# An RNN with a mixture of experts in its shadow: the recurrent step cut into two halves of the channels

## Chip, core and metric

One NeuronCore of a Trainium2 chip runs the whole kernel. The metric is device time in microseconds of one execution; the profiled execution is a further one, recorded instruction by instruction.

## The reference, cut to what matters

```python
# x: (2, 2048, 512); cond: (2, 512); Wx, Wh: 512 x 512; 8 experts of 512 hidden channels; shared branch of 1024
xw = x @ Wx + b
for t in range(2048):                       # the recurrence: 2048 dependent steps
    h = tanh(xw[:, t] + h @ Wh);  hs[:, t] = h
x1 = x + hs
shared = (silu(x1 @ w1) * (x1 @ w3)) @ w2
s = sigmoid(concat(x1, t_emb) @ router_W);  choose 2 of 8 experts by s + router_bias, gates from s
routed = sum over the two chosen e of gate_e * (gelu(x1 @ W1e[e]) @ W2e[e])
out = x1 + (shared + routed) / 3
```

Everything is float32 in and out. The kernel keeps each operand of a matmul as two float16 parts, a high and a low one, and multiplies high by high, high by low and low by high.

## The kernel before, in words

**Layout.** Channels lie on the 128 partitions in KC = 4 blocks. A *unit* is 64 time steps of both sequences, so 128 tokens; there are 32 units with recurrence. While unit n runs through its 64 steps, the engines put the other work of unit n-1 (its 128 tokens are known by then) between the steps: the shared branch, the router, the sorting of tokens into expert lists, and *tiles* of up to 128 rows for one expert. Units 0 to 4 do no tile, units 5 to 24 two each, units 25 to 31 three each. A 33rd unit without recurrence has four, and then 13 last tiles follow in a loop that the program calls the flush. Units 12 to 23 are a hardware loop, the others are written out. In units 0 to 4 the weights of the experts are split into parts as well (`act_split` L1106 on ScalarE, `split_lo` L1341 on VectorE).

**One step of the recurrence** (`pe_step` L756, `act_step` L986, `dve_sum` L1151, `dve_lo` L1157). TensorE does 16 matmuls of 32 columns with the low part of Wh and the high part of h (L761), and 16 with the high part of Wh and both parts of h (L767), all into one PSUM bank; two banks take turns. VectorE adds the three results of each output (L1154, signal `pre_ready`). ScalarE takes the tanh twice, into the high part of h (L989, signal `h_hi`, which the next step's L761 waits for) and into the history (L990, signal `h_kept`), and copies a later step's input to PSUM (L1000). VectorE subtracts to get the low part of h (L1161, signal `h_ready`), which L767 waits for. It has two waits ahead of it, for `h_hi` and `h_kept`.

```python
for j in range(KC):
    for k in range(KC):   # L761: low Wh x high h;   then wait h_ready;   L767: high Wh x both parts
        nc.tensor.matmul(zs[:, j, 0:REP * B], wpart(wh, 1, k, j * P, P), hp[:, k:k + 1, 0, :, 0]...)
```

**The work between the steps** on TensorE: XW, the input times Wx (`pe_xw` L792, 48 matmuls of 128 columns a unit); SU, the shared branch up (`pe_ups` L836, 192 of 128 columns, 24 to each of 8 blocks, two banks in turn); SD, the shared branch down (`pe_downs` L849, 24 of 512 columns); and per tile T, 4 transposes (L873), U, the expert's first product (`pe_tile_up` L884, 48 of 128 columns), and D, its second (`pe_tile_down` L895, 12 of 512 columns). There are 4 transposes each for x1 back to rows (L803) and for x (L781), and 16 small matmuls for the router. The expert of a tile is a value that TensorE's queue reads from SBUF after T (`pe_expert` L866); the addresses of U's weights and of D's moving operand depend on it. U runs over its three products in the inner loop, of which two neighbours use the same weights:

```python
THREE = ((0, 0), (0, 1), (1, 0))          # (part of the weights, part of the data)
j, r = divmod(i, KC * 3); k, tt = divmod(r, 3); q, u = THREE[tt]
nc.tensor.matmul(o[:, j * P:(j + 1) * P], we1[:, ds(e + (q * PART + k * C + j * P), P)], xgp[:, u, k, :], ...)
```

Each product's low parts are made by VectorE in one operation over 512 columns (L1249 xp, L1255 x1, L1260 x1's low part, L1284 a tile's rows, L1289 a tile's hidden values, L1296 the tile's result), those of the shared branch in operations of 128 columns (L1266, L1269, L1274).

**What sets the order.** Every engine runs its instructions in the order in which the program lists them. A planner in the kernel (`class Plan`, `plan_of` L432) fixes that order beforehand: it has a list of tasks with costs and needs, goes through the 64 steps, and puts into each step on TensorE as many whole matmuls as fit into `FILL = 0.58` of its own time units, with `STEP = 1.48` to a step, and into VectorE's and ScalarE's gaps what fits there. What doesn't fit into 64 steps all goes behind the last step. Banks: two for the recurrence, two for SU, one each for SD, for the input and the router, for U, and for T with D.

Of the kernel before, what the change touches and what calls it, by code (L numbers as in the profile page):

```python
# [38 lines left out]
def rnn_then_moe_kernel(  # L39
# [44 lines left out]
    NE = 5  # L84
    REP = 16
    ZW = (REP - 1) * B + 3 * B
    S0 = 4
    THREE = ((0, 0), (0, 1), (1, 0))
# [33 lines left out]
    with ctx:  # L122
# [15 lines left out]
        hp = sb("hp", [P, KC, 2, B, 1], f16)  # L138
# [9 lines left out]
        et = sb("et", [P, 2, P], f32)  # L148
# [62 lines left out]
        zb = [bank(f"zb{i}") for i in range(2)]  # L211
        sub = [bank(f"shared_up{i}") for i in range(2)]
        sdb = bank("shared_down")
        xb = bank("input_and_routes")
        tub = bank("tile_up")
        tdb = bank("tile_in_and_down")


        zw = [zb[i][:, 0:KC * ZW].rearrange("p (j n) -> p j n", j=KC) for i in range(2)]
        z = [zw[i][:, :, ZW - 3 * B:ZW].rearrange("p j (c b) -> p j c b", c=3) for i in range(2)]  # L220
# [25 lines left out]
        z_ready = sem("z_ready")  # L246
        seeded = sem("seeded")
        pre_ready = sem("pre_ready")
        h_kept = sem("h_kept")
        h_hi = sem("h_hi")  # L250
        h_ready = sem("h_ready")
# [51 lines left out]
        FLUSH_UP, FLUSH_DOWN = (tub, xb), (tdb, sdb)  # L303
# [4 lines left out]
        STEP = 1.48  # L308
        FILL = 0.58

        class Plan:


            def __init__(self, rnn, has_x, has_s, tiles, picks, prep):
                self.x, self.s, self.tiles, self.picks = has_x, has_s, tiles, picks
                self.last = not rnn
                self.pe = [[] for _ in range(U)]
                self.act = [[] for _ in range(U)]
                self.dve = [([], []) for _ in range(U)]
                self.sp, self.pool = [], []  # L320
# [5 lines left out]
                for k in range(tiles):  # L326
                    task("pe", ("T", k), 0.16, ("y", k - 1) if k else None, count=KC, earliest=-1.0 if k < 2 else 8.0)
                    task("act", ("xg hi", k), 0.6, ("T", k))
                    task("dve", ("xg lo", k), 0.69, ("xg hi", k))
                    task("pe", ("U", k), 0.0565, ("xg lo", k), count=JC * KC * 3)  # L330
                    task("act", ("gelu", k), 0.6, ("U", k))
                    task("act", ("hidt hi", k), 0.6, ("gelu", k))
                    task("dve", ("hidt lo", k), 0.69, ("hidt hi", k))
                    task("pe", ("D", k), 0.216, ("hidt lo", k), count=JC * 3)
                    task("dve", ("y", k), 0.75, ("D", k))
                if has_s:
                    task("dve", ("x1", 0), 0.69)
                    task("act", ("x1 hi", 0), 0.6, ("x1", 0))
                    task("dve", ("x1 lo", 0), 0.69, ("x1 hi", 0))
                    task("pe", ("ROWS", 0), 0.16, ("x1", 0), count=KC)  # L340
                    task("act", ("acc", 0), 0.6, ("ROWS", 0))
                    task("pe", ("LOG", 0), 0.03, ("x1 lo", 0), count=KC * 3 + 2)
# [7 lines left out]
                if has_x:  # L350
                    task("pe", ("XT", 0), 0.16, ("gate", RANK_LINK + 1) if has_s else None, count=KC, earliest=8.0)
                    task("act", ("xt", 0), 0.6, ("XT", 0))
                    task("act", ("xp hi", 0), 0.6, ("xt", 0))
                    task("dve", ("xp lo", 0), 0.69, ("xp hi", 0))
                    task("pe", ("XW", 0), 0.0565, ("xp lo", 0), count=JC * KC * 3)
                    for i in range(JC):
                        task("act", ("xw", i), 0.29, ("XW", 0))
                if has_s:
                    for j in range(JS):
                        task("pe", ("SD", j), 0.216, ("hid lo", j), ("acc", 0), count=3)  # L360
                    for j in range(JS):
                        task("pe", ("SU", j), 0.0565, ("x1 lo", 0), ("silu", j - 2) if j >= 2 else None, count=2 * KC * 3)
                        task("act", ("tanh", j), 0.29, ("SU", j))
                        task("dve", ("silu", j), 0.62, ("tanh", j), ("hid lo", j - 2) if j >= 2 else None)
                        task("act", ("hid hi", j), 0.3, ("silu", j))
                        task("dve", ("hid lo", j), 0.3, ("hid hi", j))
                    task("dve", ("add", 0), 0.75, ("SD", JS - 1))
                for k in range(picks):
                    for i in range(PICK_LINKS):
                        task("dve", ("pick", PICK_LINKS * k + i), 0.215,  # L370
                             ("pick", PICK_LINKS * k + i - 1) if k or i else ("gate", GATE_LINKS - 1) if has_s else None,
                             ("T", tiles + k - RING) if RING <= tiles + k < tiles + RING else None)

                end = {}

                def fits(x, on, t, limit):
                    return x[0] == on and x[4] > x[6] and x[5] <= t and all(n in end and end[n] + 0.05 <= t for n in x[3])\
                        and t + x[2] <= limit

                def run(on, t, limit, place):  # L380

                    busy = t
                    while t < limit:
                        x = next((x for x in tasks if fits(x, on, t, limit)), None)
                        if x is None:
                            t += 0.05
                            continue
                        if on == "pe":
# [6 lines left out]
                        t = busy = t + x[2]  # L395
                        if x[6] == x[4]:
                            end[x[1]] = t
                    return busy

                s = 0  # L400
                while any(x[6] < x[4] for x in tasks):
                    b, i = s * STEP, min(s, U - 1)
# [3 lines left out]
                    run("pe", b - 0.18, b - 0.18 + FILL, self.pe[i])  # L406
                    t = run("dve", b + 0.21, b + 0.72, self.dve[i][0])
                    run("act", b + (1.3 if s in prep else 0.66), b + 1.75, self.act[i])
                    run("dve", max(t, b + 0.62) + 0.2, b + (0.9 if s - 1 in prep else 1.6), self.dve[i][1])
                    s += 1  # L410
                    assert s < 999, [x for x in tasks if x[6] < x[4]]
                self.length = s
                at = sorted((t, name) for name, t in end.items())
                for t, (what, k) in at:
                    if what in ("SU", "SD", "XT"):
                        self.sp.append((min(int(t / STEP) + 1, U - 1), what, k))
                    if what in ("acc", "add"):
                        self.sp.append((min(int(t / STEP) + 1, U - 1), what, k))
                pool = [(end["pow", 0] - 3.2, "pow", 0), (end["entries", 0] - 7.0, "entries", 0)] if has_s else []
                for k in range(tiles):  # L420
                    pool.append((end["y", k - 1] + 3.0 if k else -1.0, "base", k))
                    pool.append((end["y", k], "out", k))
# [124 lines left out]
        def base_store(sp, m):  # L547
            sp.wait_ge(added, (m + 1).v())
# [5 lines left out]
        def sp_unit(sp, n, pl, further, x_next, prep=False):  # L554
            m = n - 1
            for s in range(U):
                for step, what, k in pl.sp:
# [4 lines left out]
                    if what == "SU" and (k + 2 < JS or further):  # L562
                        up_load(sp, m if k + 2 < JS else n, (k + 2) % JS)
# [109 lines left out]
        def pool_y(pool, t):  # L673
            pool.wait_ge(y_ready, (t + 1).v())
# [81 lines left out]
        def pe_step(pe, n, s):  # L756
            no, zs = step_no(n, s), zw[s % 2]
            pe.wait_ge(h_hi, (no + 1).v())
            for j in range(KC):
                for k in range(KC):  # L760
                    nc.tensor.matmul(zs[:, j, 0:REP * B], wpart(wh, 1, k, j * P, P),  # L761
                                     hp[:, k:k + 1, 0, :, 0].to_broadcast([P, REP, B]),
                                     start=(j == 0 and k == 0), stop=False, skip_group_check=True)
            pe.wait_ge(h_ready, (no + 1).v())
            for j in range(KC):
                for k in range(KC):
                    mm = nc.tensor.matmul(zs[:, j, B:B + REP * B], wpart(wh, 0, k, j * P, P),  # L767
                                          hp[:, k:k + 1, :, :, 0].to_broadcast([P, REP // 2, 2, B]),
                                          start=False, stop=(k == KC - 1), skip_group_check=True)
            mm.then_inc(z_ready, 1)  # L770

        def pe_xt(pe, n, lo, hi):

            for k in range(lo, hi):
                if k == 0:
                    pe.wait_ge(x_in[n.mod(2)], ((n.div(2) + 1) * 32).v())
                    if n.above(1):
                        pe.wait_ge(rank_used, (n - 1).v())
                    elif n.above(0):
                        pe.wait_ge(xw_ready, KC)  # L780
# [4 lines left out]
        def pe_xw(pe, n, lo, hi):  # L785
            for i in range(lo, hi):
                j, r = divmod(i, KC * 3)
                k, t = divmod(r, 3)
                q, u = THREE[t]
                if i == 0:  # L790
                    pe.wait_ge(xp_ready, (n + 1).v())
                mm = nc.tensor.matmul(xb[:, j * P:(j + 1) * P], wpart(wx, q, k, j * P, P), xp[:, u, k, :],  # L792
                                      start=(r == 0), stop=(r == KC * 3 - 1))
# [3 lines left out]
        def pe_rows(pe, m, lo, hi):  # L797
            for k in range(lo, hi):
                if k == 0:
                    pe.wait_ge(x1_ready, (m + 1).v())  # L800
                    if m.above(0):
                        pe.wait_ge(added, m.v())
# [4 lines left out]
        def pe_logits(pe, m, lo, hi, pl):  # L807
            for i in range(lo, hi):
                if i == 0:
                    pe.wait_ge(x1p_ready, (m + 1).v())  # L810
                    if pl.last:
# [602 lines left out]
```

## Time and profile before

| what | us |
|---|---|
| median of 3 runs (3438.7 to 3443.03) | 3439.42 |
| profiled execution, its own time | 3433.62 |
| its span, first to last instruction | 3431.8 |
| units 0 to 4 | 508.8 |
| units 5 to 24, two tiles each | 1955.0 |
| units 25 to 31, three tiles each (31 without XW) | 735.9 |
| 33rd unit and flush | 212.1 |

The stretches go from one unit's first tanh (L989) to the next one's. TensorE's busy time counts matmuls that are in flight, so a busy TensorE is not one at its peak; the spacing of neighbouring starts says how many it could do. The line numbers in the rows below are those of the kernel before.

### The profile page before, as it was taken

The page shows a single profiled execution, that of the slowest core. Times are in us where ns is not written, and L with a number is a line of the kernel's source. Part 1 is how long each engine was busy: PE and PEld are TensorE (multiplying, and loading weights), DVE is VectorE, ACT ScalarE, POOL GpSimd, SP SyncE. Part 2 cuts the span into 40 slices and gives each one's busy share as a digit, 9 for nine tenths or more (in the row PEclk, how much of TensorE's full clock was granted, in tenths as well). Part 3 has the DMA queues.
Part 4 walks back from the last instruction along what each step waited for, and adds up shares of the span by engine and source line. Part 5 has one row for each costly group of instructions (what it writes and reads, how often), then busy time and mean ns, then how long its engine had stood idle before and what let it go on. Part 6 is the DMA issues. An engine that isn't in the chain of part 4 may idle for free.

```text
span 3431.8 us, 186666 instructions
## 1 busy us (share of the span) xinstructions
PE 3136.9 (91%) x79752; PEld 2611.9 (76%) x79752; DVE 1445.0 (42%) x7114; ACT 1174.7 (34%) x7276; POOL 447.0 (13%) x443
## 2 busy tenths in 40 slices
PE   6788889999999999999999999999999999999976
PEld 5677677887887887777878787777787777877654
DVE  3344444444344444443444444434444434444432
ACT  4333333333333333333333333333333333333211
POOL 0000011110111111110111111101111101111233
PEclk6678889999999999999999999999999999999987
DMA  5833342233333322233333223333323233223400
GB/s 202 274 123 119 113 126 61 87 93 98 92 98 101 95 86 82 88 96 98 96 96 91 83 86 91 96 91 98 99 74 101 86 99 106 72 91 95 123 26 1
DMA packets 139537, 337.58 MB, mean 98 GB/s; under 512 B 25949, under 2 KB 25949, under 8 KB 138720
## 3 DMA queue, kind: packets, MB, share of 16 engines
q1 hardware_dynamic: 115456, 275.09, 25.7%
q0 software_dynamic: 23264, 50.52, 5.0%
q8 instruction: 644, 10.55, 1.3%
q14 instruction: 173, 1.42, 0.1%
HBM read 275.90 MB, written 60.63 MB: 98 GB/s over the span
## 4 chain that ended last, share of the span: by engine, by line
PE 82%; DMA 6%; DVE 5%; ACT 3%; issue 3%; SPq 0%; DVEq 0%; POOL 0%; POOLq 0%; ACTq 0%
PE zb L761 29%; PE zb L767 23%; PE shared_up L836 8%; PE tile_up L884 7%; PE tile_in_and_down L895 5%; DMA stream<-shared_up_parts 5%; PE shared_down L849 5%; PE input_and_routes L792 3%; ACT hp L989 3%; DVE pre L1154 2%; PE input_and_routes L884 1%; DMA shared_down_parts<-we 1%; DVE tile_room L1284 1%; PE shared_down L803 0%; PE shared_down L895 0%
## 5 line engine op out<-in xcount | busy, mean ns | idle before, releaser
L761 PEld LDWEIGHTS zb<-hp,wh 128*128 128x128 f16 x32768 | 968.8, 97 | 460.3 <-ACT hp L989 319.5
L761 PE MATMUL zb<-hp,wh 128*128 128x32 f16 x32768 | 1167.3, 178 | 161.7 <-ACT hp L989 127.2
L767 PE MATMUL zb<-hp,wh 128*128 128x32 f16 x32768 | 1140.1, 177 | 2.9 <-DVE hp L1161 1.8
L989 ACT ACTIVATE hp<-pre 128x8 f16<-128x8 f32 x2048 | 427.0, 209 | 2027.8 <-DVE pre L1154 2027.8
L767 PEld LDWEIGHTS zb<-hp,wh 128*128 128x128 f16 x32768 | 968.2, 96 | 9.3 <-DVE hp L1161 3.9
L1154 DVE TENSOR_REDUCE pre<-zb 128x8 f32<-128x24 f32 x2048 | 374.2, 183 | 951.8 <-PE zb L767 915.5
L1161 DVE TENSOR_TENSOR hp<-hist,hp 128x8 f16<-128x8 f32 x2048 | 343.8, 168 | 799.3 <-ACT hist L990 773.3
L836 PE MATMUL shared_up<-x1p,stream 128*128 128x128 f16 x6144 | 558.4, 221 | 38.3 <-DMA stream<-shared_up_parts 30.0
L836 PEld LDWEIGHTS shared_up<-x1p,stream 128*128 128x128 f16 x6144 | 411.6, 98 | 186.1 <-DMA stream<-shared_up_parts 31.9
L990 ACT ACTIVATE hist<-pre 128x8 f32<-128x8 f32 x2048 | 409.2, 200 | 0.0
L1000 ACT ACTIVATE zb<-xw 128x8 f32<-128x8 f32 x2048 | 341.2, 167 | 0.0
L884 PE MATMUL tile_up<-tile_room,we 128*128 128x128 f16 x3456 | 285.1, 226 | 25.2 <-DVE tile_room L1284 24.6
L849 PE MATMUL shared_down<-stream,hid 128*128 128x512 f16 x768 | 250.3, 392 | 13.9 <-DVE hid L1274 11.8
L895 PE MATMUL tile_in_and_down<-we,tile_room 128*128 x864 | 254.5, 377 | 3.9 <-DVE tile_room L1289 3.9
L884 PEld LDWEIGHTS tile_up<-tile_room,we 128*128 x3456 | 221.2, 100 | 45.9 <-issue 32.5
L669 POOL DMA_INDIRECT tile_room<-out,mb x78 | 80.0, 1025 | 964.5 <-DMA out<-acc 840.5
L676 POOL DMA_INDIRECT out<-tile_room,mb x78 | 85.2, 1093 | 626.4 <-DVE tile_room L1296 595.0
L627 POOL TENSOR_TENSOR pw<-base_e,nlog 128x8 f32<-128x8 f32 x32 | 54.0, 1688 | 671.4 <-ACT nlog L1036 671.4
L792 PE MATMUL input_and_routes<-xp,wx 128*128 128x128 f16 x1536 | 124.2, 223 | 8.7 <-DVE wx L1341 5.1
L636 POOL DMA_INDIRECT expert_lists<-mt,sloti x64 | 66.6, 1040 | 434.7 <-DVE sloti L1209 409.7
L792 PEld LDWEIGHTS input_and_routes<-xp,wx 128*128 128x128 f16 x1536 | 92.6, 99 | 15.9 <-issue 9.7
L658 POOL DMA_INDIRECT tile_room<-x_rows_all,mb x78 | 79.6, 1020 | 150.6 <-DMA mb<-expert_lists,first 65.1
(129 smaller groups left out, 1849.9 us busy)
## 6 DMA issues: line engine op xcount, KB each, us to landing
stream<-shared_up_parts SPq DMA_DIRECT2D x256, 512.0 KB, 3.7
stream<-shared_down_parts SPq DMA_DIRECT2D x256, 256.0 KB, 2.6
xn<-in_x SPq DMA_DIRECT2D x64, 128.0 KB
x_rows_all<-tile_room SPq DMA_DIRECT2D x4, 2048.0 KB, 9.9
tile_room<-in_L_cond_W1e SPq DMA_DIRECT2D x16, 512.0 KB, 3.8
out<-tile_room SPq DMA_DIRECT2D x4, 2048.0 KB, 13.1
x_rows_all<-acc SPq DMA_DIRECT2D x64, 128.0 KB, 2.4
out<-acc SPq DMA_DIRECT2D x64, 128.0 KB, 2.7
```

What stands on the lines that cost most here:

```text
L761: nc.tensor.matmul(zs[:, j, 0:REP * B], wpart(wh, 1, k, j * P, P), hp[:, k:k + 1, 0, :, 0].to_broadcast([P, REP, B]), start=(j == 0 and k ...
L767: mm = nc.tensor.matmul(zs[:, j, B:B + REP * B], wpart(wh, 0, k, j * P, P), hp[:, k:k + 1, :, :, 0].to_broadcast([P, REP // 2, 2, B]), sta ...
L792: mm = nc.tensor.matmul(xb[:, j * P:(j + 1) * P], wpart(wx, q, k, j * P, P), xp[:, u, k, :], start=(r == 0), stop=(r == KC * 3 - 1))
L836: mm = nc.tensor.matmul(o[:, w * P:(w + 1) * P], su[:, j % 2, w, q, k, :], x1p[:, u, k, :], start=(r == 0), stop=(r == KC * 3 - 1))
L849: mm = nc.tensor.matmul(sdb[:, :], hid[:, j, u, :], sd[:, j % 4, q, :], start=(j == 0 and i == 0), stop=(j == JS - 1 and i == 2))
L884: mm = nc.tensor.matmul(o[:, j * P:(j + 1) * P], we1[:, ds(e + (q * PART + k * C + j * P), P)], xgp[:, u, k, :], start=(r == 0), stop=(r = ...
L895: mm = nc.tensor.matmul(o[:, :], hidt[:, u, k, :], we2[:, ds(e + (q * PART + k * C), C)], start=(i == 0), stop=(i == JC * 3 - 1))
L989: nc.scalar.activation(hp[:, :, 0, :, :], pre[:, :, :, :], ACT.Tanh, scale=1.0 / WS).then_inc(h_hi, 1)
L990: nc.scalar.activation(hist[:, n.mod(2), :, :, s:s + 1], pre[:, :, :, :], ACT.Tanh, scale=1.0 / WS)\
L1000: nc.scalar.activation(z[par][:, :, 2, :], src, ACT.Copy).then_inc(seeded, 1)
L1154: nc.vector.tensor_reduce(pre[:, :, :, 0], z[s % 2].rearrange("p j c b -> p j b c"), axis=AX.X, op=ALU.add)\
L1161: nc.vector.tensor_tensor(hp[:, :, 1, :, :], hist[:, n.mod(2), :, :, s:s + 1], hp[:, :, 0, :, :], ALU.subtract)\
```

## The change

- The channels of h are cut into two halves of two blocks (`H = KC // 2`). Each half has semaphores of its own for all four signals (`z_ready`, `pre_ready`, `h_hi`, `h_ready`, and `h_kept`), its own PSUM banks (four banks for the recurrence in place of two), its own reduction, its own two tanh and its own subtraction. The copy L1000 stays one operation. `hp` gets two buffers in turn.
- TensorE does the 32 matmuls of a step in eight groups of four, ordered so that what needs only half a comes first, and half a of the result is complete after 24 matmuls.
- The other stages share the remaining four banks: SU one bank, in pairs of blocks (24 + 24 matmuls, then tanh, two products and the high and low part over 256 columns); SD one; T, router, input and XW one; U and D of a tile one. The planner lets a stage into a shared bank only when the one before it is out.
- SD and D are done in matmuls of 256 columns, twice as many. U, XW and D run over the three products in the outer loop, in the order high-high, low-high, high-low, and wait for the low part of the data only ahead of the last third. The expert's value is read a second time, after U.
- VectorE's operations of 512 columns are each cut into two of 256.
- The planner takes `STEP = 1.36`, and tries fills from 0.45 up in steps of 0.0283 until the unit's work fits into its 64 steps (a unit of it is then `max(STEP, fill + 0.83)` long); only from a fill of 0.8 on may work go behind the last step. It orders tasks by the longest path that still hangs on them.

```diff
+    THREE = ((0, 0), (1, 0), (0, 1))
+    HIGH = 2
+        zb = ctx.enter_context(nc.psum_tensor("zb", [P, 2, 2, 512], f32))
+        sub = bank("shared_up")
         sdb = bank("shared_down")
+        xb = bank("inputs_and_routes")
+        tb = bank("tile_up_and_down")
...
+            pe.wait_ge(h_hi[0], (no + 1).v())
+            low(0, 0)
+            low(1, 0)
+            pe.wait_ge(h_hi[1], (no + 1).v())
+            low(0, 1)
+            low(1, 1)
+            pe.wait_ge(h_ready[0], (no + 1).v())
+            high(0, 0)
+            pe.wait_ge(h_ready[1], (no + 1).v())
+            high(0, 1).then_inc(z_ready[0], 1)
+            high(1, 0)
+            high(1, 1).then_inc(z_ready[1], 1)
...
+            for half in range(2):
+                k = slice(H * half, H * half + H)
+                act.wait_ge(pre_ready[half], (no + 1).v())
+                nc.scalar.activation(hp[:, s % 2, k, 0, :, :], pre[:, k, :, :], ACT.Tanh, scale=1.0 / WS)\
+                  .then_inc(h_hi[half], 1)
+                nc.scalar.activation(hist[:, n.mod(2), k, :, s:s + 1], pre[:, k, :, :], ACT.Tanh, scale=1.0 / WS)\
+                  .then_inc(h_kept[half], 1)
...
+            dve.wait_ge(h_hi[half], (no + 2).v())
+            dve.wait_ge(h_kept[half], (no + 1).v())
+            nc.vector.tensor_tensor(hp[:, s % 2, k, 1, :, :], hist[:, n.mod(2), k, :, s:s + 1], hp[:, s % 2, k, 0, :, :],
+                                    ALU.subtract).then_inc(h_ready[half], 1)
...
-                j, r = divmod(i, KC * 3)
-                k, t = divmod(r, 3)
+                tt, r = divmod(i, JC * KC)
+                j, k = divmod(r, KC)
...
-        STEP = 1.48
-        FILL = 0.58
+        STEP = 1.36
+                fill = 0.45
+                while not self.place(fill):
+                    fill += 0.0283
+                step = max(STEP, fill + 0.83)
+                    if s == U and (fill < 0.8 and not self.last):
+                        return False
+                    if what == "SU" and (k + 1 < JP or further):
+                        for j in range(2 * k + 2, 2 * k + 4):
+                            up_load(sp, m if k + 1 < JP else n, j % JS)
```

## Rows read from the trace of the kernel before

**Rows 1.** The page: busy time of each engine, and the chain that ended last
```profile
PE 3136.9 (91%) x79752; PEld 2611.9 (76%) x79752; DVE 1445.0 (42%) x7114; ACT 1174.7 (34%) x7276; POOL 447.0 (13%) x443
...
PE 82%; DMA 6%; DVE 5%; ACT 3%; issue 3%; SPq 0%; DVEq 0%; POOL 0%; POOLq 0%; ACTq 0%
```

**Rows 2.** By stretch: us, busy us (count) of PE, PEld, DVE, ACT, POOL; clock; DMA
```profile
20.00:528.80 508.80, 412.00 (x11446) 358.00 (x11447) 215.92 (x979) 198.36 (x1154) 20.80 (x17) 0.74 0.47 154
528.80:2483.80 1955.00, 1869.65 (x49283) 1559.24 (x49281) 835.46 (x4271) 682.64 (x4460) 239.65 (x220) 0.99 0.31 92
2483.80:3219.70 735.90, 693.86 (x17608) 575.37 (x17606) 313.40 (x1597) 249.12 (x1574) 115.96 (x106) 0.98 0.29 90
3219.70:3431.80 212.10, 154.60 (x1329) 113.30 (x1327) 73.43 (x252) 35.68 (x71) 66.99 (x65) 0.85 0.15 42
```

**Rows 3.** Timeline of one step of unit 15: start us, us, engine, line, operation
```profile
1509.40 0.56 PE L761 MATMUL zb<-hp,wh 128*128 128x32 f16 x16
1509.55 0.17 DVE L1161 TENSOR_TENSOR hp<-hist,hp 128x8 f16<-128x8 f32 x1 [0.45 <-ACT hist L990]
...
1509.81 0.55 PE L767 MATMUL zb<-hp,wh 128*128 128x32 f16 x16
...
1510.40 0.18 DVE L1154 TENSOR_REDUCE pre<-zb 128x8 f32<-128x24 f32 x1 [0.68 <-PE zb L767]
1510.61 0.21 ACT L989 ACTIVATE hp<-pre 128x8 f16<-128x8 f32 x1 [1.10 <-DVE pre L1154]
1510.73 0.20 ACT L990 ACTIVATE hist<-pre 128x8 f32<-128x8 f32 x1
...
1510.88 0.29 PE L761 MATMUL zb<-hp,wh 128*128 128x32 f16 x5
```

**Rows 4.** Chain that ended last, in order of time, unit 15: start us, us, what
```profile
1502.85 0.20 ACT hist L990
...
1503.15 0.07 DVE hp L1161
...
1510.36 0.57 PE tile_up L884 x10
...
1511.44 0.40 PE zb L767 x16
```

**Rows 5.** The same chain behind the last step of unit 27
```profile
2788.80 5.12 DMA stream<-shared_up_parts
```

**Rows 6.** The same chain in the 33rd unit and the flush
```profile
3268.17 1.39 PE shared_up L836 x22
...
3269.77 2.81 PE tile_up L884 x32
...
3307.28 2.69 PE shared_down L895 x12
...
3311.32 0.69 DVE tile_room L1284
...
3312.25 4.83 PE input_and_routes L884 x48
3317.08 0.44 PE zb L873 x4
```

**Rows 7.** Lines L884 and L866 on TensorE's queue: ns min/median/max, first and last start
```profile
L884 PEldq FUSED_REGOPS  x2496: 37/46/51, 533.5 to 3408.1; - x192
...
L866 PEldq TENSOR_LOAD <-which x78: 295/304/582, 529.5 to 3398.3; - x78
L866 PEldq FUSED_REGOPS  x78: 151/151/165, 530.1 to 3398.7; - x78
```

**Rows 8.** Groups by line and shape: busy us, mean ns | idle before, releaser
```profile
L1274 DVE TENSOR_TENSOR hid<-gt,hid 128x128 f16<-128x128 f32 x256 | 73.9, 289 | 18.5 <-ACT hid L1048 10.3
...
L1289 DVE SCALAR_TENSOR_TENSOR tile_room<-tile_room 128x512 f16<-128x512 f32 x78 | 53.7, 689 | 101.3 <-ACT tile_room L1066 101.3
...
L1184 DVE TENSOR_REDUCE mx<-sel 128x1 f32<-128x8 f32 x64 | 10.0, 157 | 1.3 <-DVE sel L1182 0.2
```

More of the change, by code:

```diff
@@ L324, in task, with halves @@
                     tasks.append([on, name, us, [x for x in needs if x is not None], count, earliest, 0])
[L326 to L342, printed above, removed]
+                def halves(what, k, us, *needs):
+                    for half in range(2):
+                        task("dve", (what, k, half), us, *(needs if half == 0 else [(what, k, 0)]))
+                if self.s:
+                    halves("x1", 0, 0.42)
+                    task("act", ("x1 hi", 0), 0.6, ("x1", 0, 1))
+                    halves("x1 lo", 0, 0.42, ("x1 hi", 0))
+                    task("pe", ("LOG", 0), 0.03, ("x1 lo", 0, 1), count=KC * 3 + 2)
                     task("act", ("nlog", 0), 0.2, ("LOG", 0))
@@ new lines, in pieces, with ordered, released @@
+                return tasks
+            def ordered(self, tasks):
+                done, order = set(), []
+                while len(order) < len(tasks):
+                    for x in tasks:
+                        if x[1] not in done and done.issuperset(x[3]):
+                            done.add(x[1])
+                            order.append(x)
+                return order
+            def released(self, who):
+                what, k = who
+                return {"T": ("xg lo", k, 1), "LOG": ("nlog", 0), "RANK": ("gate", RANK_LINK + 1), "XT": ("xw", JC - 1)}[what]
@@ new lines, in place @@
+                    run("dve", b + 0.39, b + 0.65, self.dve[i][0])
+                    run("act", b + (1.36 if s in self.prep else 0.76), b + step + 0.24, self.act[i])
+                    if s - 1 not in self.prep and s - 2 not in self.prep:
+                        run("dve", b + 1.0, b + step + 0.1, self.dve[i][1])
+                    s += 1
+                if not all(end[x[1]] <= (U - BEHIND[x[1][0]]) * step for x in tasks if x[1][0] in BEHIND):
+                    return False
+                self.fill = fill
@@ L413, in __init__, with others @@
+                self.others(end, step)
+                return True
+            def others(self, end, step):
+                has_s, tiles, picks = self.s, self.tiles, self.picks
                 at = sorted((t, name) for name, t in end.items())
-                for t, (what, k) in at:
+                for t, (what, k, *half) in at:
+                    if half == [0]:
+                        continue
                     if what in ("SU", "SD", "XT"):
-                        self.sp.append((min(int(t / STEP) + 1, U - 1), what, k))
+                        self.sp.append((min(int(t / step) + 1, U - 1), what, k))
@@ L765, in pe_step, with low @@
[L765 to L770, printed above, removed]
+            no, zs, h = step_no(n, s), zw[s % 2], hp[:, 1 - s % 2]
+            def low(to, frm):
+                for j in range(H):
+                    for k in range(H * frm, H * frm + H):
+                        nc.tensor.matmul(zs[:, to, j, 0:REP * B], wpart(wh, 1, k, (H * to + j) * P, P),
+                                         h[:, k:k + 1, 0, :, 0].to_broadcast([P, REP, B]),
+                                         start=(frm == 0 and j == 0 and k == 0), stop=False, skip_group_check=True)
@@ new lines, in high @@
+            def high(to, frm):
+                for j in range(H):
+                    for k in range(H * frm, H * frm + H):
+                        mm = nc.tensor.matmul(zs[:, to, j, B:B + REP * B], wpart(wh, 0, k, (H * to + j) * P, P),
+                                              h[:, k:k + 1, :, :, 0].to_broadcast([P, REP // 2, 2, B]),
+                                              start=False, stop=(k == KC - 1), skip_group_check=True)
+                return mm
+            pe.wait_ge(h_hi[0], (no + 1).v())
```

490 lines of the change are left out of this document (276 added, 214 removed).

## The prediction, as it was put on record

> **What bounds the kernel now.** I read the page first: TensorE has 82% of the chain that ended last [rows 1]. A busy TensorE is not yet a full one, so the next view is the timeline of one step. From L761 to the next L761 it takes 1.48 us [rows 3], and this is a circle: L767 starts 0.41 after L761, the reduction 0.59 after that, the first tanh 0.21 later, the next L761 0.27 later. TensorE issues its 32 matmuls in 0.80 of it, 25 ns each (0.40 for 16 [rows 4]). What it does between the steps, ten U matmuls in 0.57 [rows 4], fits into the remaining 0.68. So the step is bound by the latency of the circle, and TensorE has room. By stretch, units 5 to 24 take 1955.0 us, 97.75 each, against 64 x 1.48 = 94.7; the other 3.0 are late tables, transfers and queues. A unit of three tiles takes over 105, since the work that found no place stands behind the last step and waits there even for a transfer of 5.12 us [rows 5]. The granted clock is 0.99 in units 5 to 24, so 2.4 GHz, and 0.74 in units 0 to 4, a mix of 2.4 and 1.2 GHz [rows 2].
>
> **The new step.** Half a is complete after 24 of 32 matmuls, so its reduction starts 8 x 25 ns = 0.20 earlier: 1.48 - 0.20 = 1.28. Three further circles go through half b. Its reduction starts when the one of today does, 1.00 us into the step (0.41 + 0.59), its first tanh at 1.21. Half a's two tanh start 0.20 earlier, 0.12 apart [rows 3], so ScalarE is free by then. Half b's h reaches TensorE at 1.21 + 0.27 = 1.48, and is needed only 8 matmuls, 0.20, into the next step: 1.28 again. The third circle is longer: b's second tanh starts 0.12 after its first, at 1.33, and lasts 0.20; the subtraction follows 0.10 later, as now (1502.85 + 0.20 to 1503.15 [rows 4]: L1161 has two waits), lasts 0.17, and TensorE needs some 0.06 to see it (0.06 lies between the end of L989 and L761 [rows 3]): 1.86. Group high(0, 1) wants it 20 matmuls, 0.50, into the next step: 1.36. Halved operations are little shorter, as a reduction to one column of 8 still takes 157 ns against some 180 of L1154 [rows 8, 3]; three of them give 0.02 back. Behind each of the two added waits on TensorE only the rest of the step is queued, whose end these circles count already. I take 1.34, with 1.28 and 1.40 as ends: the lower if the subtraction's second wait overlaps the first, the upper if each extra wait costs another 0.02.
>
> **The work between the steps.** Per unit of two tiles: 336 matmuls of 128 columns at 57 ns [rows 4], 19.2 us; 48 of 512 columns at 0.22 (2.69 for 12 [rows 6]), 10.6, the same when they become 96 of 256; 16 transposes at 0.11 to 0.15 (0.44 for 4 [rows 6]), 2.0; 16 small ones at 25 ns, 0.4. Together 32.2, 0.50 a step. With the recurrence a step needs 1.30 of TensorE on average, about what the new circle takes, so TensorE becomes the second bound. Spread evenly, a unit would take 64 x 1.34 = 85.8. The plan can't spread it evenly: the chains of needs leave holes, and it raises its fill until the unit fits. If that ends after five raises at 0.59, 54 steps of 0.80 + 0.59 and ten of 1.34 make 88.5. I take 86.5, nearer the lower, as many steps end below the fill.
>
> **Addresses, a cost that the diff doesn't name.** U's weights lie at an address that TensorE's queue calculates. Before, two neighbours of three share it: 2496 calculations for 3456 + 288 = 3744 matmuls, exactly two of three [rows 7]. After, every U matmul has another address than the one before it. Where the queue isn't ahead, 32 U matmuls take 2.81 us, 88 ns each, where 22 of SU with fixed addresses take 1.39 just before, 63 ns [rows 6]: 88 x 3/2 = 0.13 us for a calculation. Within a step today's ten U carry seven of them, 0.92 us, and none shows, because the queue works ahead during the recurrence. So the rest of a step costs the queue at most 1.48 - 0.92 = 0.56, and ten calculations make it 1.86 at most against 1.39: 0.047 us per U matmul, 4.5 us for 96 of them. The lower end is 0, if the queue is far enough ahead. I take 3.0 (4.5 with three tiles), nearer the upper, since the row shows every calculation in full as soon as the lead is gone.
> The lead is where a rule and a row differ. The Trainium skill, Advanced Engine Details and Errata, section Engine Queue Depths, gives TensorE a queue of 64 instructions; by that, 32 pairs of weight load and matmul, a whole recurrence, could wait in it and the term would be 0. The unpaced U row speaks against a lead that lasts, and I stay with 3.0.
> The second read of the expert's value is 0.30 + 0.15 us on that queue [rows 7], 0 to 0.45 of it seen; 0.25 each, 0.5 a unit (0.75 with three tiles).
>
> **VectorE and ScalarE.** A half of 256 columns lies between 289 and 689 ns [rows 8], at 0.42, so a pair costs 0.15 more, some 14 pairs a unit; the recurrence's small operations double. All this lies in the gaps beside TensorE's filling, which covers it as long as nothing stands ahead of the next reduction when it is due. VectorE has 835 of 1955 us busy [rows 2], so the cover holds in the mean, not everywhere: 0 to 5 us a unit, I take 0.5, as the planner's windows are cut to the small sizes. ScalarE gets two more tanh, 0.12 apart, hidden in the same way. SU's single bank makes TensorE wait for tanh and products; that comes as empty filling, inside the two ends above. SyncE issues the same loads, two in a row; POOL waits for twice the count of the same signal. Both cost nothing on the path while the load has a pair of blocks' time, several us, to land.
>
> **The sum** (against the profiled execution, span 3431.8, 1.8 less than its own time, which is 5.8 below the median):
> - units 5 to 24: 86.5 + 3.0 addresses + 0.5 values + 3.0 lateness as now + 0.5 = 93.5; x 20 = 1870, so -85.
> - units 25 to 31: 48 U, 12 D and 4 transposes more make 38.1, 0.60 a step. Evenly 64 x 1.40 = 89.6; with a fill of 0.70, after nine raises, 54 x 1.50 + 10 x 1.34 = 94.4; I take 91.5 + 4.5 + 0.75 + 3.0 + 0.5 = 100.25, unit 31 about 97: 698.5, so -37. The heap behind the last step is gone.
> - units 0 to 4: 320 steps x 0.14 = 45 at most; at 0.74 of the clock the filling is slower and covers part of it. 0 to 45, I take 40, as they have little filling.
> - 33rd unit and flush: U no longer waits for the low part (0.69 + 0.23 less a tile [rows 6]), but takes up to 48 x 0.13 = 6.3 in place of 4.83, and the value is read again. -10 to +15; I take +5.
> Sum -157: 3275 span, about 3282 on the median's scale. I forecast **3280 us**.
>
> **TensorE's rate, where a rule speaks against this.** The sum rests on 57 ns for a matmul of 128 columns and 0.22 us for one of 512 [rows 4, 6]. The Trainium skill, TensorE: Matmul & The Clock Gate, section Back-to-back issue gap, states 81 ns and 131 ns as what weight load and matmul sustain. By it the filling would be 336 x 0.024 = 8.1 us more and 48 x 0.09 = 4.3 us less, some 4 us a unit more, and the forecast about 110 higher. The trace decides, and I keep its values.
>
> **The rivals.**
> *The halves don't overlap.* The place is b's path through the two in-order queues: its tanh stands behind a's two on ScalarE, its subtraction behind a's on VectorE, and any operation put between pushes it. If that holds the circle at 1.48, units 5 to 24 are 94.7 + 2.5 + 0.5 + 3.0 + 0.5 = 101.2 (+69), units 25 to 31 gain 12, the first five nothing, the end costs 5: +62, **3501**. It decides from a circle of about 1.44 on. For it: five operations a step on ScalarE, four on VectorE. Against it: they start 0.12 apart [rows 3], not one after the other's end. 11%.
> *The circle is 1.40*, by waits that I don't see in today's step: 89.6 + 7.0 = 96.6 for two tiles (-23), 103.7 for three (-13), -26 in the first five, +5: **3382**. 20%.
> *The addresses stay hidden*, because the queue gets ahead in every wait, or the third pass reuses the first one's: 20 x 3.0 + 7 x 4.5 = 91 less, **3189**. The U row speaks against it. 17%. The Trainium skill, Advanced Engine Details and Errata, section Engine Queue Depths, gives the depth by which the first of these would hold.
>
> **The numbers.** My forecast has 50%. The remaining 2% are a circle near break-even, no change that can be seen. A measurement of this kernel tells 0.2% from no change. Faster: 50 + 17 + 20 = 87%; within 0.2%: 2%; slower: 11%. The range takes in the addresses at nothing and further lateness of 5 us a unit, and the second rival: 3150 to 3390.
>
> **What would show it.** The median distance from a half's first tanh to the next step's should be near 1.34 in steps with little filling, and 1.39 in full ones. Steps with ten U should be longer, near 1.8, with weight loads waiting for nothing that the profile names; if they are not, the addresses are hidden. Before high(0, 1) TensorE should wait for half b's subtraction in empty steps. No step should carry a heap at a unit's end. The forecast is wrong if the empty step is over 1.44, or if VectorE's reductions start late behind its other work in most steps.

## The result, and the profile after

The changed kernel takes 3291.37 us (median of 4 runs, 3282.02 to 3294.97) against 3439.94 of the kernel before beside it: a ratio of 0.9563, 95% interval 0.9541 to 0.9584. The forecast was 3280, with a range of 3150 to 3390. The profiled execution took 3294.97 us with a span of 3293.2, against 3431.8: 139 us less.

The page of the changed kernel, busy time and chain:
```profile
PE 3080.4 (94%) x81456; PEld 2858.3 (87%) x81456; DVE 2010.2 (61%) x11277; ACT 1547.9 (47%) x11117; POOL 440.6 (13%) x443
...
PE 85%; DVE 5%; issue 4%; ACT 3%; DMA 2%; DVEq 0%; SPq 0%; POOLq 0%; ACTq 0%
```
Against [rows 1], VectorE and ScalarE do far more (2010 against 1445 us, 1548 against 1175) and the kernel is faster: both have the same share of the chain as before (5% and 3%), so most of the added work lies beside it. DMA falls from 6% of the chain to 2%.

The same kernel by stretch, cut at the first tanh of units 0, 5 and 25 and of the last step (columns as in [rows 2]):
```profile
20.30:504.80 484.50, 411.79 (x11542) 378.34 (x11543) 309.89 (x1676) 259.55 (x1762) 18.92 (x16) 0.80 0.50 161
504.80:2375.00 1870.20, 1812.12 (x50243) 1699.63 (x50242) 1181.98 (x6793) 915.94 (x6861) 238.42 (x221) 0.98 0.35 97
2375.00:3078.50 703.50, 681.09 (x18034) 638.04 (x18033) 436.11 (x2498) 329.36 (x2411) 112.47 (x106) 0.98 0.35 96
3078.50:3293.20 214.70, 168.87 (x1552) 136.46 (x1550) 75.34 (x295) 34.08 (x66) 67.21 (x66) 0.86 0.15 37
```
Beside [rows 2] this is -24, -85, -32 and +3 us; the forecast had -40, -85, -37 and +5. [Rows 2] cut 1.4 us behind the last step's first tanh; with the same cut in both, the last two are -31 and +1.

An empty step of unit 6 in the changed kernel (timeline; the last column is the idle time before, and who ended it):
```profile
683.96 0.20 ACT L1116 ACTIVATE hp<-pre 128x4 f16<-128x4 f32 x1
...
684.02 0.57 PE L841 MATMUL zb<-hp,wh 128*128 128x32 f16 x16 [0.30 <-ACT hp L1116]
684.07 0.19 ACT L1118 ACTIVATE hist<-pre 128x4 f32<-128x4 f32 x1
684.16 0.36 DVE L1290 TENSOR_TENSOR hp<-hist,hp 128x4 f16<-128x4 f32 x2 [0.24 <-ACT hist L1118]
...
684.43 0.62 PE L849 MATMUL zb<-hp,wh 128*128 128x32 f16 x16
...
684.89 0.37 DVE L1283 TENSOR_REDUCE pre<-zb 128x4 f32<-128x12 f32 x2
685.09 0.20 ACT L1116 ACTIVATE hp<-pre 128x4 f16<-128x4 f32 x1 [0.76 <-DVE pre L1283]
...
685.35 0.32 PE L841 MATMUL zb<-hp,wh 128*128 128x32 f16 x6 [0.30 <-ACT hp L1116]
```
From L841 to L841 it is 1.33 us. Everything stands twice now, 0.20 apart. The 16 high matmuls take 0.62 where 0.55 is usual: the fifth starts 0.07 late, since the second subtraction ends at 684.52 (684.16 + 0.36). Over the 80 empty steps of units 5 to 24 the median is 1.33.

### The profile page after: what moved, and what is told of

It is laid out like the page before. It is cut to its first block, busy times and chain, and to the rows that moved or that the text cites. A ratio compares the mean times of both kernels' runs of the same rounds, so it can differ in the third digit from the quotient of the medians.

```text
span 3293.2 us, 200930 instructions
## 1 busy us (share of the span) xinstructions
PE 3080.4 (94%) x81456; PEld 2858.3 (87%) x81456; DVE 2010.2 (61%) x11277; ACT 1547.9 (47%) x11117; POOL 440.6 (13%) x443
## 4 chain that ended last, share of the span: by engine, by line
PE 85%; DVE 5%; issue 4%; ACT 3%; DMA 2%; DVEq 0%; SPq 0%; POOLq 0%; ACTq 0%
PE zb L841 24%; PE zb L849 23%; PE shared_up L947 11%; PE tile_up_and_down L996 10%; PE tile_up_and_down L1010 5%; PE shared_down L960 5%; PE inputs_and_routes L905 3%; ACT hp L1116 2%; DVE pre L1283 2%; PE inputs_and_routes L983 1%; DVE hp L1290 1%; PE inputs_and_routes L996 1%; DMA stream<-shared_up_parts 1%; DVE tile_room L1429 1%; DVE acc L1412 1%
## 5 line engine op out<-in xcount | busy, mean ns | idle before, releaser
L1116 ACT ACTIVATE hp<-pre 128x4 f16<-128x4 f32 x4096 | 824.0, 201 | 1544.7 <-DVE pre L1283 1543.4
L841 PE MATMUL zb<-hp,wh 128*128 128x32 f16 x32768 | 1158.6, 178 | 107.1 <-ACT hp L1116 79.8
L841 PEld LDWEIGHTS zb<-hp,wh 128*128 128x128 f16 x32768 | 1039.8, 97 | 200.1 <-ACT hp L1116 143.3
L849 PE MATMUL zb<-hp,wh 128*128 128x32 f16 x32768 | 1183.3, 177 | 23.1 <-issue 20.0
L849 PEld LDWEIGHTS zb<-hp,wh 128*128 128x128 f16 x32768 | 1012.1, 96 | 30.8 <-issue 24.2
L1283 DVE TENSOR_REDUCE pre<-zb 128x4 f32<-128x12 f32 x4096 | 678.9, 170 | 564.5 <-PE zb L849 468.8
L1290 DVE TENSOR_TENSOR hp<-hist,hp 128x4 f16<-128x4 f32 x4096 | 669.5, 164 | 548.4 <-ACT hist L1118 479.0
L1118 ACT ACTIVATE hist<-pre 128x4 f32<-128x4 f32 x4096 | 788.3, 193 | 0.0
L996 PE MATMUL tile_up_and_down<-tile_room,we 128*128 128x128 f16 x3456 | 375.2, 227 | 14.5 <-ACT tile_room L1181 11.1
L996 PEld LDWEIGHTS tile_up_and_down<-tile_room,we 128*128 x3456 | 268.4, 98 | 71.9 <-issue 20.5
L960 PE MATMUL shared_down<-stream,hid 128*128 128x256 f16 x1536 | 256.0, 274 | 0.8 <-ACT acc L1159 0.8
L1010 PE MATMUL tile_up_and_down<-we,tile_room 128*128 x1560 | 242.1, 273 | 2.2 <-ACT tile_room L1193 2.1
L1010 PEld LDWEIGHTS tile_up_and_down<-we,tile_room 128*128 128x128 f16 x1560 | 131.9, 96 | 21.6 <-issue 3.1
L905 PE MATMUL inputs_and_routes<-xp,wx 128*128 128x128 f16 x1536 | 136.4, 224 | 7.9 <-DVE wx L1488 5.6
```

Of the source, the lines that this page charges most:

```text
L841: nc.tensor.matmul(zs[:, to, j, 0:REP * B], wpart(wh, 1, k, (H * to + j) * P, P), h[:, k:k + 1, 0, :, 0].to_broadcast([P, REP, B]), start= ...
L849: mm = nc.tensor.matmul(zs[:, to, j, B:B + REP * B], wpart(wh, 0, k, (H * to + j) * P, P), h[:, k:k + 1, :, :, 0].to_broadcast([P, REP // ...
L960: mm = nc.tensor.matmul(part(half, sdb), hid[:, j, u, :], part(half, sd[:, j % 4, q, :]), start=(j == 0 and i == 0), stop=(j == JS - 1 and ...
L996: mm = nc.tensor.matmul(o[:, j * P:(j + 1) * P], we1[:, ds(e + (q * PART + k * C + j * P), P)], xgp[:, u, k, :], start=(i == 0), stop=(tt ...
L1010: mm = nc.tensor.matmul(part(half, o), hidt[:, u, k, :], we2[:, ds(e + (q * PART + k * C + half * (C // 2)), C // 2)], start=(i == 0), sto ...
L1116: nc.scalar.activation(hp[:, s % 2, k, 0, :, :], pre[:, k, :, :], ACT.Tanh, scale=1.0 / WS)\
```

## The experiments

All times in a group stand beside the kernel before on the same chip (3432.91 to 3435.66 us); where two experiments are compared, I take the difference of their ratios to it, times 3436.

**The recurrence put back, the rest as changed.**
```
-            pe.wait_ge(h_hi[1], (no + 1).v())
...
-            pe.wait_ge(h_ready[1], (no + 1).v())
-            high(0, 1).then_inc(z_ready[0], 1)
+            high(0, 1)
             high(1, 0)
-            high(1, 1).then_inc(z_ready[1], 1)
+            high(1, 1).then_inc(z_ready[0], 1)
...
-            for half in range(2):
-                k = slice(H * half, H * half + H)
+            for half in range(1):
+                k = slice(0, KC)
```


> The changed kernel with the recurrence alone put back: one reduction, two tanh and one subtraction over all 512 channels, one bank per parity, one signal each; planner, fills and the other stages stay as changed. Theory (the step's circle is the source): the circle goes back to 1.48 us, so 64 x 1.48 = 94.7, plus 3 lateness and some 2.5 of addresses, make about 100 for a unit of two tiles instead of 93.5 (+130 over units 5 to 24), about 104 for three tiles (+25), and the 24 us of units 0 to 4 come back: 3430 to 3490 us, not faster than the kernel before. Rival (the plan and the vanished heap carry the gain): 3340 or less.

Measured: 3455.79 us, ratio 1.0059 (1.0038 to 1.0080). The step in its timeline:
```profile
611.18 0.57 PE L841 MATMUL zb<-hp,wh 128*128 128x32 f16 x16
...
612.18 0.18 DVE L1281 TENSOR_REDUCE pre<-zb 128x8 f32<-128x24 f32 x1 [0.68 <-PE zb L849]
612.40 0.21 ACT L1114 ACTIVATE hp<-pre 128x8 f16<-128x8 f32 x1 [0.82 <-DVE pre L1281]
612.66 0.41 PEld L841 LDWEIGHTS zb<-hp,wh 128*128 128x128 f16 x14 [0.24 <-ACT hp L1114]
```
and its stretches, units 5 to 24 and 25 to 31:
```profile
526.00:2520.30 1994.30, 1904.88 (x50241) 1652.50 (x50240) 794.24 (x4231) 668.79 (x4300) 238.89 (x221) 0.97 0.32 91
2520.30:3240.70 720.40, 689.11 (x18034) 626.20 (x18033) 300.14 (x1603) 243.71 (x1517) 112.07 (x106) 0.97 0.32 93
```
The step is 1.48 again. A unit of two tiles is 99.7 us (100 expected), so the rest of the change alone costs 2 us a unit there against the 97.75 of [rows 2]. Units 25 to 31 gain some 14 (with the same cut in both): the last step of units 25 to 30, 8.9 to 13.0 us with 52 matmuls of filling in the kernel before, is 1.48 here and has none. The halves are the whole gain and pay for the rest: 170 us lie between this kernel and the changed one.

**A fixed address** for the weights of U and D. This kernel leaves out the choice of the expert.
```
-            return pe.value_load(which[0:1, slot(t):slot(t) + 1], min_val=0, max_val=(E - 1) * 2 * PART)
+            pe.value_load(which[0:1, slot(t):slot(t) + 1], min_val=0, max_val=(E - 1) * 2 * PART)
+            return 0
```


> The changed kernel with every U and D reading the weights of one expert at a fixed address (so the wrong expert's weights for most tiles); the value reads stay. Theory (address calculations lengthen the steps of the first 32 U pairs): in the trace the first 32 U matmuls of a tile take 1.47 us more than at 55 ns; 61 tiles in units 5 to 31 give 90 us back, the end some 5 to 20: 3175 to 3205 us, and steps with ten U fall from 1.73 to about 1.37. Rival (the time is taken by something else as soon as the addresses are gone, such as lateness of tables): 3270 or more.

Measured: 3173.15 us, ratio 0.9224 (0.9201 to 0.9247). First the changed kernel, three U steps of a tile of unit 15 (timeline, TensorE alone): two of the first 32 pairs, then one of the last 16.
```profile
1438.65 1.38 PE L996 MATMUL tile_up_and_down<-tile_room,we 128*128 128x128 f16 x10
1439.92 0.56 PE L841 MATMUL zb<-hp,wh 128*128 128x32 f16 x16
...
1440.73 1.09 PE L996 MATMUL tile_up_and_down<-tile_room,we 128*128 128x128 f16 x10
...
1452.76 0.72 PE L996 MATMUL tile_up_and_down<-tile_room,we 128*128 128x128 f16 x10
1453.32 0.56 PE L841 MATMUL zb<-hp,wh 128*128 128x32 f16 x16
```
Then the same with a fixed expert:
```profile
1405.51 0.72 PE L997 MATMUL tile_up_and_down<-tile_room,we 128*128 128x128 f16 x10
1406.87 0.72 PE L997 MATMUL tile_up_and_down<-tile_room,we 128*128 128x128 f16 x10
1408.23 0.72 PE L997 MATMUL tile_up_and_down<-tile_room,we 128*128 128x128 f16 x10
```
Ten U from the first 32 take up to 1.27 us to the next L841, ten from the last 16 take 0.56, and with a fixed address all do, one step every 1.36. Where the calculations are, the changed kernel's queue shows (columns as in [rows 7]):
```profile
L996 PEldq FUSED_REGOPS  x2496: 37/46/51, 507.3 to 3268.6; - x192
```
and on D's line:
```profile
L1010 PEldq FUSED_REGOPS  x1248: 42/46/51, 533.4 to 3275.6; - x179
```
In the kernel before, D's line has these instead:
```profile
L895 PEldq ALU_OP  x624: 32/32/42, 545.3 to 3414.1; - x156
```
U still has 2496, as in [rows 7], 32 for the 48 matmuls of a tile: the last 16 find the addresses of the first 16 in registers. The other 1248 are D's, 16 a tile, where the kernel before had 8 shorter ALU_OP a tile. By the code D's base is now its own, from the second read of the value, and its matmuls are twice as many; what each of the two did was not separated. The size is as expected, not the split: units 5 to 24 give back 44 us (1826.3 left) and units 25 to 31 34.5, 78 of the 90 expected, and the end 29, where I had expected 5 to 20. Another 8 are in units 0 to 4 (476.2 left), which do no tile: that stretch takes 475 to 485 us in kernels that change nothing in it.

**Five a step.** The plan may place five of the first 32 U in a step.
```
-                        and t + x[2] <= limit and bank_free(x)
+                        and t + x[2] <= limit and bank_free(x) and (x[1][0] != "U hi" or self.hi < 5)
...
```


> The changed kernel with a plan that places at most five of the first 32 U matmuls in one step and fills the rest of the step with other work. Theory (the queue has a lead for about five calculations in every step, as spacings of 55, 55, 55, 55, 68, 124, 123 ns show): nearly all of the 1.47 us a tile goes, less some 10 us for the higher fill that three-tile units then need: 3205 to 3240 us. Rival (the first matmuls of every step pay as well, or the longer chain of a tile makes other things late): 3275 or more.

Measured: 3215.83 us, ratio 0.9365 (0.9347 to 0.9383). Nothing is left out, and the count of calculations is the same; they only lie in steps where the queue has room for them. This gives 68 of the 116 us that the fixed address gives. Where steps pace the work it gives nearly all: in the profiled executions units 5 to 24 take 1826.4 us and units 25 to 31 672.1, against 1826.3 and 669.0 with the fixed address. The difference is mostly the end (211.1 against 185.5), where the flush does all 48 U of a tile in a row.

**One wait less** before the subtraction.
```
-            dve.wait_ge(h_hi[half], (no + 2).v())
             dve.wait_ge(h_kept[half], (no + 1).v())
```


> The changed kernel without the subtraction's first wait (for the f16 tanh), which the second wait (for the f32 tanh behind it on ScalarE) covers. Theory (the third circle, through half b's second tanh and subtraction, sets the empty step, and two waits cost the subtraction some 0.05 us): high(0, 1) starts 0.52 instead of 0.57 into an empty step, and the empty step falls from 1.33 to about 1.29; with some 600 such steps 10 to 25 us less, 3266 to 3281 us. Rival (the second wait is already hidden behind the first, and the 0.11 us between tanh and subtraction is latency): 3291, step 1.33 as it is.

Measured: 3241.03 us, ratio 0.9433 (0.9416 to 0.9451), so 45 us. An empty step of it, in the timeline:
```profile
660.83 0.56 PE L841 MATMUL zb<-hp,wh 128*128 128x32 f16 x16 [0.30 <-ACT hp L1116]
660.88 0.19 ACT L1118 ACTIVATE hist<-pre 128x4 f32<-128x4 f32 x1
660.90 0.36 DVE L1289 TENSOR_TENSOR hp<-hist,hp 128x4 f16<-128x4 f32 x2 [0.17 <-ACT hist L1118]
...
661.24 0.55 PE L849 MATMUL zb<-hp,wh 128*128 128x32 f16 x16
...
662.09 0.27 PE L841 MATMUL zb<-hp,wh 128*128 128x32 f16 x4 [0.30 <-ACT hp L1116]
```
The subtraction starts 0.07 after TensorE's first matmul instead of 0.14, L849 runs through in 0.55, and the step is 1.26 to 1.27. What the wait cost is one instruction on VectorE's queue in the changed kernel:
```profile
L1289 DVEq EVENT_SEMAPHORE  x4096: 21/21/50, 20.6 to 3079.0; - x196
```
The wait for the f32 tanh became an instruction of its own, and the subtraction starts 66 ns after the start of that one (684.096 and 684.162 in the step above): it stands between the last signal and the work. The Trainium skill, Perfetto Trace Analysis, section Identifying Dependency Chains, says that an instruction that waits on multiple engines may have event-semaphore instructions put ahead of it. Here both waits are on one engine, ScalarE, and the trace has the 4096 above; with one wait less, 663 are left on the line of the wait. The mechanism came as expected, the gain at twice its size: the stage of units 0 to 4, where 300 of 320 steps have at most eight matmuls of filling, gave 20 us by itself, units 5 to 24 another 20.

**The same edit in the kernel before:** the subtraction without its wait for `h_hi`.

> The kernel before without the same first wait of the subtraction. Theory (the wait is worth its time only where the subtraction lies on the step's circle, and in the kernel before it doesn't: TensorE asks for it 0.41 us into the step, after all 16 low matmuls): the step stays at 1.48 us and the time within 0.2%, 3430 to 3447. Rival (a wait less on VectorE is time saved in any kernel): some 45 us less, about 3395.

Measured: 3414.91 us, ratio 0.9946 (0.9933 to 0.9958). Neither theory: the median step stays at 1.48, yet 18 us go. The reduction's line tells where. In this kernel (idle time before, and who ended it):
```profile
L1154 DVE TENSOR_REDUCE pre<-zb 128x8 f32<-128x24 f32 x2048 | 374.6, 183 | 1060.6 <-PE zb L767 1034.3
```
and in the kernel before:
```profile
L1154 DVE TENSOR_REDUCE pre<-zb 128x8 f32<-128x24 f32 x2048 | 374.2, 183 | 951.8 <-PE zb L767 915.5
```
The reduction waits longer for TensorE, so VectorE is ready earlier: the subtraction, and the filling work behind it, end sooner. Steps of units 5 to 24 over 0.06 us longer than 1.484 were some 280 and are some 170. So the wait also delayed reductions behind filling work; some of the 45 us above will be of this kind, and how much was not separated.

**The high groups in another order.**
```
-            pe.wait_ge(h_ready[1], (no + 1).v())
-            high(0, 1).then_inc(z_ready[0], 1)
             high(1, 0)
+            pe.wait_ge(h_ready[1], (no + 1).v())
+            high(0, 1).then_inc(z_ready[0], 1)
```


> The changed kernel with the four groups of high matmuls in the order (0, 0), (1, 0), (0, 1), (1, 1), so that half b's subtraction is needed four matmuls later, but half a is complete after 28 of 32 matmuls instead of 24. Theory (two circles lie close together: half a's own at 1.27, as the run without the wait left it, and the third at 1.33): the third one's stall before high(0, 1) goes, half a's circle grows by 4 x 25 ns to 1.37, so empty steps become 1.37 instead of 1.33 and full ones stay at 1.36: 5 to 25 us more, 3292 to 3315. Rival (only the path through the subtraction matters): empty steps of 1.27 to 1.30 and 3270 or less.

Measured: 3331.22 us, ratio 0.9696 (0.9683 to 0.9708), 46 more than the changed kernel. Its empty step:
```profile
690.69 0.56 PE L841 MATMUL zb<-hp,wh 128*128 128x32 f16 x16 [0.40 <-ACT hp L1116]
...
691.10 0.55 PE L849 MATMUL zb<-hp,wh 128*128 128x32 f16 x16
691.14 0.48 DVE L1429 SCALAR_TENSOR_TENSOR tile_room<-tile_up_and_down,mb,tile_room 128x256 f32<-128x256 f32 x1
691.59 0.27 DVE L1283 TENSOR_REDUCE pre<-zb 128x4 f32<-128x12 f32 x2
...
692.05 0.22 PE L841 MATMUL zb<-hp,wh 128*128 128x32 f16 x2 [0.40 <-ACT hp L1116]
```
1.37 as expected, and no stall in L849. The price was double, because full steps didn't stay at 1.36: those with ten fillings went from a median of 1.37 to 1.43.

**Pairs that share an address.** U's order inside a tile as before the change; U waits for the low part.
```
...
-                tt, r = divmod(i, JC * KC)
-                j, k = divmod(r, KC)
...
+                jk, tt = divmod(i, 3)
+                j, k = divmod(jk, KC)
```


> The changed kernel with U's order inside a tile put back: for each block of weights high x high and high x low stand side by side and share one address, so U waits for the low part of x; planner as changed but for that need. The count of calculations stays 32 for 48 matmuls, but ten U carry seven in place of ten. Theory (a step hides about five, each further one costs 124 - 55 = 69 ns): 0.56 us a tile in place of 1.47, 61 tiles, some 55 us less: 3225 to 3250 us. Rival (only the number of calculations counts, and the later start of U costs more): 3280 or more.

Measured: 3262.55 us, ratio 0.9498 (0.9482 to 0.9514), 22 less than the changed kernel, not 55. In the profiled executions units 5 to 31 give back 45 us (1848.6 and 680.5 left), but the end takes 15 more (229.5): in the flush U's later start is not hidden. So the order of the passes does cost the steps time, and buys the flush some.

**Both gains together:** five a step, and one wait less.

> The changed kernel with both at once: at most five of the first 32 U matmuls in a step, and the subtraction without its first wait. Theory (they act in different steps, one in steps full of U, the other in those that are nearly empty): the gains of 3215.83 and 3241.03 us against some 3287 add up: 3160 to 3185 us. Rival (steps shortened by the one give the other nothing): 3200 or more.

Measured: 3167.25 us, ratio 0.9236 (0.9220 to 0.9252). Against 0.9563 that is 112 us, and 68 + 45 is 113: they add up. This kernel leaves nothing out and is faster than the one before and the changed one; a unit of two tiles takes 90.0 us.

**Seven a step**, with the one wait.

> As the run with five U matmuls a step and one wait, but with seven a step. Theory (a step hides about five calculations and each further one costs 69 ns): two too many in 4.6 steps a tile are 0.6 us, 61 tiles some 38 us more, less 10 us for the lower fill (0.705 in place of 0.733) that three-tile units get: 3185 to 3205 us against 3167. Rival (the lead is longer than five, or the plan's holes cost as much as the calculations): 3150 to 3172.

Measured: 3202.07 us, ratio 0.9314 (0.9296 to 0.9333), 27 more than with five. A step hides about five calculations, not seven.

**One read of the value**, with the fixed expert, so that the choice of the expert is left out here too.

> As the run with a fixed address for all experts, and the second read of the expert's value left out too. Theory (a read of the value costs TensorE's path 0.25 us, the prediction's term): 61 reads less in units 5 to 31 are 15 us, 3155 to 3162 us against 3173. Rival (the queue hides the read behind its lead): within 5 us of 3173.

Measured: 3150.64 us, ratio 0.9175 (0.9162 to 0.9189): 17 us less than with both reads. In the profiled executions units 5 to 24 go from 1826.3 to 1803.5 and units 25 to 31 from 669.0 to 661.2; 30.6 us by 61 reads is 0.50 each, 17 by all 78 is 0.22. The first is an upper end: the two profiled executions lie 32 us apart, more than the medians do.

Not tried: halves that share a bank, as TensorE would write it while VectorE reads it. The Trainium skill, PSUM — Partial Sum Buffer, section PSUM bank collisions raise a hardware error, says that two engines must not touch one bank in the same quadrant at once; no run here shows it.

## Why the prediction was right, and where it was not

- *The new step: right.* Forecast 1.34, measured 1.33, and by the circle that was named: through half b's second tanh and subtraction to high(0, 1). Without the wait it falls to 1.27, the forecast's first circle (1.28); with the subtraction due four matmuls later and half a complete four later it is 1.37. Steps with ten fillings take 1.37 (1.39 forecast). The measured step rules out the first two rivals (1.48 and 1.40), and the unhalved run shows the gain's place.
- *A unit of two tiles: 93.5 forecast, 93.5 measured, the terms not quite.* Addresses were 3.0 and measure 2.2 a unit (44 us by 20); two reads of the value were to show 0.5 and measure 0.4 (two of 0.22) to 1.1 (22.8 by 20). What is left, 93.5 - 2.2 - 1.1 = 90.2 up to 90.9, was 90.0 in the forecast: that the sum is exact is in part luck.
- *Addresses: the sum right, the working wrong.* "Every U matmul has another address than the one before it" holds, but not that each needs a calculation. The first 32 bear the whole cost (in the tile of unit 15, 1.47 us more than at 55 ns), the last 16 none; the mean that I put on all 96 happened to cover it. The rival by which the third pass reuses the first one's addresses was half true, and worth nothing, as the first two passes bear the cost. That D's address instructions would go from 624 to 1248 was overlooked; its matmuls stand 111 ns apart in the mean, against 108 for SD with fixed addresses.
- *The queue's lead: right.* Steps with nine or ten U take 1.79 in the median where eight or more calculations fall into them, and 1.36 where none does; the runs with five and seven put the lead at about five. By the rule that I had weighed and rejected (the Trainium skill, Advanced Engine Details and Errata, section Engine Queue Depths) all of it would have been hidden; these rows speak against drawing that from it.
- *TensorE's rate:* SU's pairs stand 55 ns apart in the median, D's and SD's of 256 columns 108. The trace's values were the ones to use. By the rate of the Trainium skill, TensorE: Matmul & The Clock Gate, section Back-to-back issue gap, the forecast would by estimate have been some 110 us higher, and too high by 100.
- *Units of three tiles:* 703.5, forecast 698.5; no step at a unit's end carries a heap.
- *33rd unit and flush:* +5 forecast, +1 to +3 measured. A fixed address gives 29 us back there, so larger terms than the +5 shows nearly cancel.
- *Units 0 to 4: the step that missed.* I forecast -40 of at most -45, "as they have little filling"; it was -24. 320 steps by 0.15 is 48, but the time above the empty step grew from 34 us to 58, nearly all in single steps over 1 us late (from 8 us to 38). The chain that ended last there, in unit 1 of the changed kernel:
```profile
118.47 8.17 DMA tile_room<-in_L_cond_W1e
...
136.74 1.29 issue
...
142.39 2.11 issue
...
158.97 2.21 issue
163.73 5.08 DMA stream<-shared_up_parts
...
201.01 2.03 issue
```
  Transfers for the preparation and stretches in which TensorE waited for nothing that the profile shows ("issue") don't get shorter with the step. The transfers can be named, as in the kernel before. Most of what was added is "issue": in the chain of these units, pieces of it over 0.8 us were 2, together 3.3 us, and are 13, together 20.0. In 12 of the 13 a 16 KB transfer of instructions (queue q8 of the page) starts in the 1.7 us before the piece, where about a third would have one by chance. The piece at 142.39 parts the 16 high matmuls behind the tenth, where the code has no wait, 0.2 us after such a transfer began. This points at code that arrives late, but no run tests it: the unhalved kernel has as many such transfers there (90 against 91), and 2 pieces, 2.8 us. Why the faster step would meet them more often stays open.
- *VectorE:* reductions started over 0.03 us late in 23% of the steps of units 5 to 24, which is not "most", as the forecast's limit was.

## What to carry to other kernels

When a loop is bound by a circle of latencies, cut it in halves, then draw every new circle: the one that sets the step may go through the second half's last operation, and there an instruction that only waits (66 ns here) is on the path. Addresses that come from a register cost TensorE's queue time by the step, not in sum: a few between other work are free (five here), ten in a row are not, so spread them. When a base is read again, count the address instructions anew: on D's line they went from 624 to 1248 here, of a longer kind, with its halved matmuls as the other possible cause.

## What the runs showed that I had not expected

- A second wait cost 66 ns here between the last signal and the start of VectorE's instruction, and the wait that comes last may be the one that stands apart, as the wait for the f32 tanh does here.
- A wait taken off VectorE gave 18 us (0.5%) in a kernel whose step it did not shorten, since the filling behind it ended sooner.
- A halved tanh takes 201 ns in the mean, against 209 whole, a halved reduction 170 against 183: the halves gain by overlap alone.
